# The row maxima of four graph attentions, each taken over two halves of the columns

## The edit

Each look becomes two instructions, over the first and the second half of the columns. The first starts from -3e38 and writes plane 0 of `smax`; the second starts from that value and writes plane 1, from which `shift` reads. In the sweeps the first half comes behind the weighting where the whole look stood, and the second half behind the next step of the loop (the next weighting with four heads; with one head, the next score and, where one is due, weighting). In the stage of the scores the two halves follow each other. The semaphore `seen` counts two for each look, and all that waits for it waits for twice the number.

```diff
--- before.py
+++ after.py
@@ -1306,7 +1306,7 @@
             def _(sp):
                 for k in range(looks.ahead // per):
                     if k >= n_mask:
-                        sp.wait_ge(seen, (k - n_mask + 1) * per)
+                        sp.wait_ge(seen, 2 * (k - n_mask + 1) * per)
                     to = looks.all[k * per][0]
                     sp.dma_start(mask[:, k % n_mask, :], far[to * P:(to + 1) * P, :]).then_inc(mask_in[k % n_mask], 16)
 
...
@@ -1396,10 +1396,13 @@
                         dve.wait_ge(mask_in[k % n_mask], 16 * (k // n_mask + 1))
                     if n < per:
                         dve.wait_ge(es_out, (n + 1) * len(quads))
-                    if n:
-                        dve.wait_ge(seen, n)
-                    dve.tensor_tensor_reduce(junk[:], es_rows(o), mask[:, k % n_mask, :], 1.0, -3e38, ALU.subtract, ALU.max,
-                                             smax[:, o, t:t + 1]).then_inc(seen, 1)
+                    for b in range(2):
+                        part = slice(b * n_pad // 2, (b + 1) * n_pad // 2)
+                        if n or b:
+                            dve.wait_ge(seen, 2 * n + b - (1 - b))
+                        dve.tensor_tensor_reduce(junk[:, part], es_rows(o)[:, part], mask[:, k % n_mask, part], 1.0,
+                                                 -3e38 if b == 0 else smax[:, 0, o, t:t + 1], ALU.subtract, ALU.max,
+                                                 smax[:, b, o, t:t + 1]).then_inc(seen, 1)
 
                 def split_scores():
                     link = Link(dve, step)
...
@@ -1532,7 +1535,7 @@
                 pool.sem_inc(tops_ready, 1)
                 for sp in range(1, len(spans)):
                     if looks.since(looks.at[sp + 1]) > 0:
-                        pool.wait_ge(seen, looks.since(looks.at[sp + 1]))
+                        pool.wait_ge(seen, 2 * looks.since(looks.at[sp + 1]))
                     tops.shift(pool, link, sp, (tops_turned, sp))
                     pool.sem_inc(tops_ready, 1)
 
@@ -1648,16 +1651,18 @@
 
             @block.vector
             def _(dve):
-                def look(n):
+                def look(n, b):
                     t, h = looks.all[n]
                     i = looks.since(n)
                     k = i // per
-                    if i % per == 0:
+                    part = slice(b * n_pad // 2, (b + 1) * n_pad // 2)
+                    if i % per == 0 and b == 0:
                         dve.wait_ge(mask_in[k % n_mask], 16 * (k // n_mask + 1))
-                    if i:
-                        dve.wait_ge(seen, i)
-                    dve.tensor_tensor_reduce(junk[:], es_rows(h), mask[:, k % n_mask, :], 1.0, -3e38, ALU.subtract, ALU.max,
-                                             smax[:, h, t:t + 1]).then_inc(seen, 1)
+                    if i or b:
+                        dve.wait_ge(seen, 2 * i + b - (1 - b))
+                    dve.tensor_tensor_reduce(junk[:, part], es_rows(h)[:, part], mask[:, k % n_mask, part], 1.0,
+                                             -3e38 if b == 0 else smax[:, 0, h, t:t + 1], ALU.subtract, ALU.max,
+                                             smax[:, b, h, t:t + 1]).then_inc(seen, 1)
 
                 def finish(sp, k, part):
                     r, t0, m = spans[sp]
@@ -1693,8 +1698,10 @@
                         at = i - per * (lag + 4)
                         if at >= 0 and at // 6 < backs and at % 6 < 3:
                             finish(sp - 1, at // 6, at % 6)
+                    for n in looks.after.get(u - 1, ()):
+                        look(n, 1)
                     for n in looks.after.get(u, ()):
-                        look(n)
+                        look(n, 0)
                 for k in range(backs):
                     for part in range(3):
                         finish(len(spans) - 1, k, part)
...
@@ -1764,7 +1771,7 @@
         ed = self.ec[:, 1, ts]
         v, low, neg = self.top[:, 0, ms], self.top[:, 1, ms], self.top[:, 2, ms]
         both, high, mid, rest = self.both[:, :, ms], self.high[:, :, ms], self.mid[:, :, ms], self.rest[:, :, ms]
-        link(pool.tensor_tensor(v, self.smax[:, 0, ts], ed, ALU.add))
+        link(pool.tensor_tensor(v, self.smax[:, 1, 0, ts], ed, ALU.add))
         link(pool.tensor_scalar(low, v, -SLOPE, None, ALU.mult))
         link(pool.tensor_scalar(neg, v, 0.0, SLOPE - 1.0, ALU.max, ALU.mult))
         link(pool.tensor_tensor(neg, low, neg, ALU.add))
...
@@ -1933,13 +1940,16 @@
             def _(dve):
                 link = Link(dve, fin)
 
-                def look(n):
+                def look(n, b):
                     t, i = looks.all[n][0], looks.since(n)
-                    dve.wait_ge(mask_in[i % n_mask], 16 * (i // n_mask + 1))
-                    if i:
-                        dve.wait_ge(seen, i)
-                    dve.tensor_tensor_reduce(junk[:], es_rows(0), mask[:, i % n_mask, :], 1.0, -3e38, ALU.subtract, ALU.max,
-                                             smax[:, 0, t:t + 1]).then_inc(seen, 1)
+                    part = slice(b * n_pad // 2, (b + 1) * n_pad // 2)
+                    if b == 0:
+                        dve.wait_ge(mask_in[i % n_mask], 16 * (i // n_mask + 1))
+                    if i or b:
+                        dve.wait_ge(seen, 2 * i + b - (1 - b))
+                    dve.tensor_tensor_reduce(junk[:, part], es_rows(0)[:, part], mask[:, i % n_mask, part], 1.0,
+                                             -3e38 if b == 0 else smax[:, 0, 0, t:t + 1], ALU.subtract, ALU.max,
+                                             smax[:, b, 0, t:t + 1]).then_inc(seen, 1)
 
                 def finish(sp):
                     _, t0, m = spans[sp]
@@ -1973,8 +1983,10 @@
                                                      op1=ALU.mult).then_inc(weighted, k)
                         if t == 1 and sp:
                             finish(sp - 1)
+                        for n in looks.after.get(v - 1, ()):
+                            look(n, 1)
                         for n in looks.after.get(v, ()):
-                            look(n)
+                            look(n, 0)
                 finish(len(spans) - 1)
 
 
@@ -1998,7 +2010,7 @@
         es_own = s.sb("es_own", [P, n_own, n_pad])
         mask = s.sb("mask", [P, 2 if per == 2 else 3, n_pad], BF16)
         junk = s.sb("junk", [P, n_pad], BF16)
-        smax = s.sb("smax", [P, heads, nt])
+        smax = s.sb("smax", [P, 2, heads, nt])
 
         tops = HeadTops(s, spans, heads, ec, ed_parts, smax) if heads > 1 else OneTops(s, spans, ec, smax)
 
```

More of the change, by code:

```diff
@@ L1319, in _ @@
                 tops.blank(pool, cols_set)
-                pool.wait_ge(seen, looks.at[1])
+                pool.wait_ge(seen, 2 * looks.at[1])
                 pool.wait_ge(stored, 4)
@@ L1518, in _ @@
                         if i >= n_mask:
-                            sp_.wait_ge(seen, (i - n_mask + 1) * per)
+                            sp_.wait_ge(seen, 2 * (i - n_mask + 1) * per)
                         to = looks.all[k * per][0]
@@ L1725, in shift @@
         high, mid = self.high[:, :, ms], self.mid[:, :, ms]
-        link(pool.tensor_tensor(v, self.smax[:, own, ts], ed, ALU.add))
+        link(pool.tensor_tensor(v, self.smax[:, 1, own, ts], ed, ALU.add))
         link(pool.tensor_scalar(low, v, -SLOPE, None, ALU.mult))
@@ L1834, in _ @@
                         if i >= n_mask:
-                            sp_.wait_ge(seen, i - n_mask + 1)
+                            sp_.wait_ge(seen, 2 * (i - n_mask + 1))
                         to = looks.all[k][0]
```

## The computation

```python
xw = x @ W
e = leaky_relu((xw @ a_src)[src] + (xw @ a_dst)[dst], 0.2)
m = segment_max(e, dst)                  # one maximum for each destination node
ex = exp(e - m[dst])
alpha = ex / (segment_sum(ex, dst)[dst] + 1e-16)
out = segment_sum(alpha[:, None] * xw[src], dst)
```

## The kernel as it stood

| | |
|---|---|
| median of 3 runs | 5443.0 us |
| profiled execution | 5449.51 us, span 5447.8 us |
| granted TensorE clock, mean | 0.898 |
| TensorE busy | 4366.7 us (80%) |
| VectorE busy | 3256.5 us (60%) |
| ScalarE busy | 2139.9 us (39%) |
| GpSimd busy | 1283.5 us (24%) |

### Its profile

How to read it: one execution, slowest core, us unless ns; L and a number is a source line. 1 busy time by engine, 2 the same in 40 slices (tenths; PEclk the granted TensorE clock), 3 DMA queues, 4 the chain that set the end, 5 groups by cost and what they waited for, 6 DMA issues and landing times. The chain is left out here.

```text
span 5447.8 us, 58991 instructions
## 1 busy us (share of the span) xinstructions
PE 4366.7 (80%) x18760; PEld 2872.4 (53%) x18760; DVE 3256.5 (60%) x6250; ACT 2139.9 (39%) x4248; POOL 1283.5 (24%) x1495
## 2 busy tenths in 40 slices
PE   1447568986885989899997999899699696989777
PEld 1345456763113767777775222222477564757466
DVE  7867462115987568721115898996697645454633
ACT  0003232125882055522223887788555211020422
POOL 1577777702210011000000211210101120000055
PEclk9968789996887989989998899899799698999889
DMA  8305442136544745410001443443354334645087
GB/s 349 127 1 164 139 152 60 40 95 202 163 132 163 236 169 186 109 38 0 0 0 61 165 161 120 160 157 105 143 194 137 108 115 128 222 127 175 25 217 217
DMA packets 450293, 715.97 MB, mean 131 GB/s; under 512 B 113886, under 2 KB 252372, under 8 KB 444508
## 3 DMA queue, kind: packets, MB, share of 16 engines
q1 hardware_dynamic: 398844, 669.11, 37.2%
q0 software_dynamic: 31488, 22.97, 1.9%
q10 hardware_dynamic: 19680, 20.48, 1.2%
HBM read 587.08 MB, written 130.00 MB: 132 GB/s over the span
## 5 line engine op out<-in xcount | busy, mean ns | idle before, releaser
L1592 PE MATMUL l2g_a_agg_acc<-all_x,l2g_a_h 128*65 128x512 f32 (+1 forms) x1400 | 643.9, 584 | 24.6 <-ACT l2g_a_agg_flat L1617 21.1
L427 POOL DMA_INDIRECT table<-first_count,first_cell x416 | 451.8, 1086 | 283.5 <-DVE first_cell L375 148.8
L1690 DVE SCALAR_TENSOR_TENSOR all_x<-all_x,l2g_a_agg_counts 128x512 f32<-128x512 f32 (+1 forms) x700 | 404.9, 626 | 116.1 <-ACT all_x L1641 104.3
L1630 ACT ACTIVATE l2g_a_agg_z<-l2g_a_agg_z 128x512 f32<-128x512 f32 (+1 forms) x700 | 344.5, 538 | 141.4 <-PE l2g_a_agg_z L1572 116.5
L2235 DVE SCALAR_TENSOR_TENSOR all_x<-l1f_moe_py,l1f_gate,all_x 128x256 f32 x200 | 96.8, 484 | 443.1 <-PE l1f_moe_py L2192 443.1
L1641 ACT ACTIVATE all_x<-l2g_a_agg_z 128x512 f32<-128x512 f32 (+1 forms) x700 | 353.5, 567 | 0.1
L1043 PE MATMUL l3g_agg_acc<-l3g_agg_halves,l3g_agg_exact 128*128 128x512 f32 x1250 | 303.2, 397 | 51.1 <-DVE l3g_agg_exact L1096 46.1
L1592 PEld LDWEIGHTS l2g_a_agg_acc<-all_x,l2g_a_h 128*65 128x65 f32 x1400 | 169.3, 144 | 286.0 <-issue 205.4
L2219 ACT ACTIVATE l1f_moe_hid<-l1f_moe_ph,l1f_vec 128x640 f32<-128x640 f32 x160 | 141.5, 884 | 421.2 <-PE l1f_moe_ph L2206 421.2
L1883 PE MATMUL l1g_gat_agg_acc<-l1g_gat_h,l1g_gat_agg_p 128*128 128x257 f32 x1250 | 285.9, 389 | 21.8 <-DVE l1g_gat_agg_p L1971 15.0
L1883 PE MATMUL l2g_b_agg_acc<-l2g_b_h,l2g_b_agg_p 128*128 128x257 f32 x1250 | 284.1, 387 | 21.3 <-DVE l2g_b_agg_p L1971 14.4
(11 more groups left out here) (834 smaller groups left out, 9249.2 us busy)
## 6 DMA issues: line engine op xcount, KB each, us to landing
l3g_agg_counts<-table SPq DMA_DIRECT2D x250, 320.0 KB, 3.4
l2g_a_agg_counts<-table SPq DMA_DIRECT2D x300, 256.0 KB, 4.5
table<-counting_eye_rows SPq DMA_DIRECT2D x25, 1600.0 KB, 37.3
l0g_agg_counts<-table SPq DMA_DIRECT2D x125, 320.0 KB, 4.7
l1g_agg_counts<-table SPq DMA_DIRECT2D x125, 320.0 KB, 3.5
l2g_a_mask<-far SPq DMA_DIRECT2D x50, 800.0 KB, 4.4
l1g_gat_agg_counts<-table SPq DMA_DIRECT2D x150, 256.0 KB, 3.9
l2g_b_agg_counts<-table SPq DMA_DIRECT2D x150, 256.0 KB, 3.9
```

What stands on the lines that cost most here:

```text
L427: pool.indirect_dma_start(self.table, bass.IndirectOffsetOnAxis(ap=self.cell[:, b, p:p + 1], axis=0), self.count(b, p), None, bounds_check ...
L1592: pe.matmul(to, rhs(t, r * per + h), p[:, u % n_p, 0:n], start=(t == 0), stop=(t == nt - 1), skip_group_check=True).then_inc(summed, 1)
L1630: act.activation(z[:, u % nz, 0:n], z[:, u % nz, 0:n], ACT.Relu, scale=1.0 - SLOPE).then_inc(bent, 1)
L1690: dve.scalar_tensor_tensor(out=w, in0=w, scalar=1.0, in1=counts[:, b % n_counts, 0:n], op0=ALU.min, op1=ALU.mult).then_inc(weighted, 1)
```

## Forecast, written ahead of the run

The prediction took TensorE and VectorE as nearly balanced in the sweeps. Its terms, 12 + 9 + 8 - 8 = 21 us, gave 5464 us; it predicted 5462 us, range 5430 to 5487 us.

## Measured

Change in run time: +0.34%.

The changed kernel takes 5462.7 us (median of 8 runs, 5459.7 to 5469.7), the kernel before 5444.2 us in the same comparison. The ratio is 1.0034, 95% interval 1.0025 to 1.0043: slower by about 18.5 us. The profiled execution took 5469.66 us, span 5467.9 us.

A forecast was written before the change was run, and what follows sets the result against it.

The forecast's parts named there:

- Added instructions in the sweeps: In the sweeps: 174 more instructions cost 23 us of VectorE, half of it on the path, 12 us.
- The stages that make the scores: In the scores stages: 40 more back-to-back instructions, 11.6 us at 0.29 us each, counted as 9 us lost.
- The last maximum one step later: With one head: TensorE waits for shifts 0.7 us longer at each of 11 turns, 8 us lost.
- What halves give back: Weightings wait about 1.7 us, not 3.4; TensorE's waits for l2g_a's span finish and for weightings shrink, 8 us gained.
- strongest way to the other side: Even supply halves three TensorE waits, saving 28 us; additions fall idle except 9 us in scores stages: 5424 us.

## Review

### Why the prediction was right in the sum, and where two of its terms were wrong

The change loses 18.5 us (5444.2 to 5462.7 us), and two causes of about equal size make it up: VectorE's time for the 174 added instructions in the sweeps, called the price here, 9 to 10 us; and the later place of the second half, about 8 us. Four kernels with halves separate them:

| ratio to the kernel before | second half one step later | second half where the whole look stood, first half one step ahead of it |
|---|---|---|
| all columns, VectorE +22 us in the sweeps | 1.0034 (the change) | 1.0019 |
| 128 columns left out, VectorE +0 us | 1.0016 | 1.0002 |

Each ratio has an interval of 0.0009 to either side. Down the columns the price is 0.0018 and 0.0017, 9 to 10 us; along the rows the place is 0.0015 and 0.0014, about 8 us. By their intervals each of these four differences is uncertain by about 0.0013, but the two of each pair agree, and taking away both ends at the time before.

Term by term:

- **Added instructions in the sweeps: 12 us forecast, 9 to 10 us measured.** The forecast took 0.13 us a look from the fixed cost of the two shapes of the look, 23 us of VectorE, and counted half on the path. VectorE's busy time rose by 22.4 us, and a little under half of it came out. The 0.13 us was right by luck: it was read from the lengths of records, whose ends overlap what follows. From its start to the read of its result a whole look takes 3.41 us and the halves take 1.74 and 1.80 us. So 0.07 us is the price of the cut, and 0.06 us more goes to the second half, which starts from a value in memory; the forecast did not have that. In the profiles of the two sweeps with one head the price is less than 1 us, so most of it falls elsewhere. With whole looks the same kind of price counts for more: one further instruction of 64 columns behind each whole look added 34.7 us of VectorE and 28 us of time (21 to 34 us by the interval). Why halves carry the price more lightly stays open. It is not simply that they are even: a cut 64 columns before the end took the time of the change (ratio 1.0036 against 1.0034).
- **The stages that make the scores: 9 us forecast, about 1 us measured.** This step failed. It charged 40 more instructions with 0.29 us each, as if each had to wait out the one before, as the whole looks did (3.64 us from start to start). After the change a pair takes 3.69 us from start to start. The second half waits for the value that it starts from, and begins 0.11 us after the read of the first. The next first half begins together with the read before it; in the same edit its wait was loosened by one. The four stages went from 209.8 to 211.0 us. The forecast carried the old wait over to the new instructions instead of reading from the diff which of them still wait.
- **The last maximum one step later: 8 us forecast, about 8 us measured for the place, but not where the forecast had it.** The forecast had TensorE wait 0.7 us longer at each of 11 turns with one head. The cost is indeed in the two sweeps with one head: with the later place they take 330.9 and 330.0 us, and 330.5 and 329.6 us with the price taken out; with the halves one step earlier 327.0 and 326.1 us, and 327.0 and 325.7 us without price. That is 7.4 to 7.8 us for the two together. But TensorE's waits for the shifts, over 12 turns, account for 3.2 to 3.7 us of it (31.4 against 28.2 us with price, 30.5 against 26.8 without), about 0.3 us a turn. Most of the rest is TensorE's own work, which took 4.2 us longer with price and 3.5 us longer without, at a granted clock lower by 0.01 in each sweep. Why the clock is lower there is not shown, so the size of this term is in part luck.
- **What halves give back: 8 us forecast, none measured.** This step failed too. It supposed that TensorE's waits for the finish of a span in l2g_a and for the shifts come from weightings that stand behind a whole look. With price and place taken out those waits are 30.4, 13.7 and 13.1 us against 30.5, 14.1 and 13.2 before, each over the same turns, and the time is that of before (ratio 1.0002, 0.9993 to 1.0011, which allows a gain of 4 us and not of 8). They belong to the turn of a span, not to a look. In the change itself the wait for the finish grew, to 36.4 us. It is 32.7 us with the halves one step earlier and 31.4 us with the price taken out, so it takes both price and place to make it long.

So the sum of 21 us was near the measured 18.5 because a loss of 8 us too much and a gain of 8 us too much cancelled. That is luck. The forecast's strongest way to the other side, an even supply that saves 28 us, did not happen at all. Theories of one cause, price or place, both fell: moving the halves one step earlier left 1.0019, shortening them left 1.0016.

TensorE's granted clock is a rival only in part. Executions of one kernel differ in it, and a lower clock goes with a longer time: the kernel before took 5437.1 us at 0.902 and 5455.8 us at 0.897. But at the same clock, 0.898, four executions of the changed kernel took 5460.2 to 5466.4 us, and six of the kernel before, in later comparisons, took 5443.8 to 5455.6 us. On average the changed kernel ran at 0.8982 and the kernel before at 0.8995; whether that lower clock follows from TensorE's idle moments was not tried. Among the profiles of these kernels the sweep of l2g_a lasts from 814.6 to 832.0 us, more than the timed runs differ, so the sizes of price and place are taken from the ratios.

### What to carry to other kernels

Cutting a long side task in two can pay only where somebody waits for it, and here nothing measurable came of it; look first whether the waits one hopes to shrink belong to the task or to the turn at which they are seen. Where the engine is busy most of the time, here 86 to 94%, a cut has a price for each look, here 0.13 us of the engine, and a piece that is moved behind a later step also ends later for all who wait for the last piece, however small that piece is. When a sum is made of several terms, test them apart: two wrong terms can give the right total.

### What the runs showed of the hardware that was not expected

The second halves, which start from a value in memory, took 0.06 us more than the first halves, which start from a constant (1873 against 1814 ns at 1,600 columns, 1271 against 1206 at 1,024), and 64 columns with such a start still took 0.28 us in the records. The two halves also read different columns, and the start was not tried alone. In the timeline the first half takes 1.74 us to its accumulator read (3105.11 to 3106.85), 0.06 us more than 1.05 ns for each of 1,600 columns. The Trainium skill, "Vector Engine (DVE) Microarchitecture Reference", section 5.2, gives 1.0417 ns for a column and about 75 ns for each instruction after overlap. By that estimate a first half would take 1.74 us, and the trace agrees.

Small GpSimd instructions last as long as the look beside them. In the scores stage of l1g_gat one over four columns took 3.55 us next to a whole look of 3.49 us before the change, and 1.65 us next to a half after it, while its neighbours without a look beside them take 0.19 to 0.25 us. The first line is from before the change, the others from after it:

```profile
1954.19 3.55 POOL L1767 TENSOR_TENSOR l1g_gat_top<-l1g_gat_smax,l1g_gat_ec 128x4 f32<-128x4 f32 x1 [28.76 <-DVE l1g_gat_smax L1401]
...
1956.76 1.65 POOL L1774 TENSOR_TENSOR l1g_gat_top<-l1g_gat_smax,l1g_gat_ec 128x4 f32<-128x4 f32 x1 [29.23 <-ACT l1g_gat_h L1379]
1958.50 1.87 POOL L1775 TENSOR_SCALAR l1g_gat_top<-l1g_gat_top 128x4 f32<-128x4 f32 x1
...
1964.10 0.23 POOL L1778 TENSOR_SCALAR l1g_gat_top<-l1g_gat_ec 128x4 f32<-128x4 f32 x1
```

With halves GpSimd has four such instructions done when the last look ends (1964.0 us), against two before. The Trainium skill, "SBUF — State Buffer", section "Who interferes with whom", says that a VectorE instruction with two SBUF inputs contends with a GpSimd instruction that reads SBUF, and that their shared port pair is an exclusive lock. The trace agrees with that: the GpSimd instruction that began at 1956.76 us ended at 1958.41, and the half look beside it ran from 1956.53 to 1958.35.
